# Routing of a mixture of experts in two parts: twelve batches inside the last attention steps, four between shared tiles

**Profile.** The page is one execution under the profiler, slowest core; times in us unless marked ns, Lnnn a source line. Parts: engine busy times, 40 slices in busy tenths (PEclk is TensorE's granted clock), DMA queues, the critical chain, the costliest instruction groups (busy, mean ns, idle before and its releaser), DMA issues.

```text
span 443.0 us, 10073 instructions
## 1 busy us (share of the span) xinstructions
PE 353.6 (80%) x2917; PEld 295.2 (67%) x2918; DVE 286.7 (65%) x1075; ACT 277.9 (63%) x932; POOL 229.7 (52%) x251
## 2 busy tenths in 40 slices
PE   0286766999999999999999968189809999999940
PEld 0285656677777777777776638089809899989930
DVE  2839385877888888888878884745404555555614
ACT  1374594999999999999999834135403444444410
POOL 5024843667777666667664621067750434444430
PEclk9997995999999999999999995579967999999995
DMA  6726292000000000000000000011111221112118
GB/s 184 208 71 195 67 226 36 2 2 1 3 1 0 3 1 1 3 1 2 2 2 1 2 1 0 0 42 57 49 54 37 56 60 54 46 55 59 42 24 268
DMA packets 29190, 21.28 MB, mean 48 GB/s; under 512 B 4288, under 2 KB 26842, under 8 KB 29150
## 3 DMA queue, kind: packets, MB, share of 16 engines
q1 hardware_dynamic: 23392, 14.23, 12.6%
q0 software_dynamic: 2240, 4.23, 2.8%
q10 hardware_dynamic: 3518, 2.33, 1.8%
HBM read 12.95 MB, written 8.21 MB: 48 GB/s over the span
## 4 chain that ended last, share of the span: by engine, by line
PE 72%; DVE 12%; ACT 5%; DMA 4%; issue 4%; POOL 2%; ACTq 0%; POOLq 0%; DVEq 0%
PE bank L1098 56%; PE bank L1095 17%; POOL sent_rows L487 2%; DMA xnT<-result_rows 1%; DMA q_space<-in_L_cond_g_dram 1%; ACT p_space L631 1%; DVE p_space L902 1%; ACT xn L558 1%; DVE p_space L776 1%; DVE norm_in L747 1%; DVE xn L879 1%; DMA sent_rows<-biasm_space,row_index 1%; DVE stat L751 1%; ACT pT L646 0%; DMA result_rows<-oT_space,dest_ring 0%
## 5 line engine op out<-in xcount | busy, mean ns | idle before, releaser
L631 ACT ACTIVATE p_space<-p_space,low 128x129 f32<-128x129 f32 x256 | 99.0, 392 | 1.1 <-DVE low L906 1.1
L456 POOL TENSOR_TENSOR p_space<-p_space,inv 128x516 f32<-128x516 f32 x64 | 67.0, 1047 | 61.6 <-DVE inv L914 61.6
L902 DVE SCALAR_TENSOR_TENSOR p_space<-bank,rn,biasm_space 128x129 f32<-128x129 f32 x256 | 72.1, 345 | 22.6 <-PE bank L1098 22.3
L447 POOL TENSOR_TENSOR biasm_space<-bias,madd 128x516 f32<-128x516 f32 x64 | 75.5, 1191 | 7.3 <-DVE p_space L902 7.3
L493 POOL DMA_INDIRECT result_rows<-oT_space,dest_ring x38 | 37.3, 983 | 62.0 <-DVE dest_ring L1078 62.0
L711 ACT ACTIVATE biasm_space<-bank 128x384 f32<-128x384 f32 x54 | 26.6, 492 | 56.1 <-PE bank L1095 56.1
L631 ACT ACTIVATION_READ_ACCUMULATOR p_space<-p_space,low 128x1 f32 x256 | 48.6, 190 | 0.0
L1098 PE MATMUL bank<-GH,yh 128*128 (+1 forms) x108 | 41.0, 380 | 7.5 <-DVE yl L1049 7.5
L1098 PE MATMUL bank<-DT,biasm_space 128*128 (+1 forms) x324 | 45.6, 278 | 1.3 <-ACT biasm_space L711 1.3
L1095 PE MATMUL bank<-ident,p_space 128*128 128x128 f32 (+1 forms) x272 | 45.9, 285 | 0.4 <-ACT pT L646 0.4
L906 DVE TENSOR_REDUCE low<-p_space 128x4 f32<-128x516 f32 x64 | 44.2, 691 | 2.2
(11 more groups left out here) (211 smaller groups left out, 710.9 us busy)
## 6 DMA issues: line engine op xcount, KB each, us to landing
sent_rows<-fill_row SPq DMA_DIRECT2D x1, 2470.0 KB, 14.4
q_space<-sent_rows SPq DMA_DIRECT2D x38, 65.0 KB, 1.8
xs<-in_x_dram SPq DMA_DIRECT2D x4, 256.0 KB, 6.4
bias<-bias_rows SPq DMA_DIRECT2D x1, 1024.0 KB, 5.9
xn<-result_rows SPq DMA_DIRECT2D x4, 256.0 KB, 5.4
xnT<-result_rows ACTq DMA_DIRECT2D x4, 256.0 KB, 5.9
out_dram<-xs SPq DMA_DIRECT2D x4, 256.0 KB, 2.4
o_space<-in_L_ffn_rd_dram SPq DMA_DIRECT2D x5, 176.0 KB, 4.0
```

The costliest lines, as they stand in the source:

```text
L447: nc.gpsimd.tensor_tensor(biasm[:, b % 2, heads, :], bias[:, heads, :], madd[:, b:b + 1, :].to_broadcast([P, HC, KEYS]), ALU.add).then_inc ...
L456: nc.gpsimd.tensor_tensor(v, v, spread(inv[:, b % 2, heads], KEYS), ALU.mult).then_inc(p_normed, 1)
L631: last = nc.scalar.activation(v, v, ACT.Exp, bias=low[:, b % 2, h:h + 1], accum_out=den[:, b % 2, h:h + 1])
L902: last = nc.vector.scalar_tensor_tensor(Pb[:, q, h, :], src, rn[:, q, h:h + 1], biasm[:, q, h, :], ALU.mult, ALU.add)
```

**Old kernel.**

| what | value |
|---|---|
| median of three runs | 444.87 us (444.44 to 445.14) |
| profiled execution | 444.73 us, span 443.0 us |
| PE busy | 353.6 us (80%) |
| DVE busy | 286.7 us (65%) |
| ACT busy | 277.9 us (63%) |
| POOL busy | 229.7 us (52%) |
| chain that ended last | PE 72%, DVE 12%, ACT 5%, DMA 4%, issue 4%, POOL 2% |

**Task.**

```python
def _L0_cond_ref(x, mask, ...):                 # x: (16, 128, 128)
    ...                                         # norm, q/k/v, l2norm, bias, softmax
    out = out.transpose(0, 2, 1, 3).reshape(b, n, HEADS * DIM_HEAD)
    return ln(out @ Wout, g_out)

def _L0_ffn_ref(x, sg, su, sd, rg, ru, rd, wr, rb):
    H, I, E_ROUTED, TOP_K = (128, 352, 7, 2)
    shared_out = _expert(x, sg, su, sd)         # silu(x @ g.T) * (x @ u.T), then @ d.T
    logits = x @ wr.T + rb
    probs = softmax(logits)
    scores, idx = jax.lax.top_k(probs, TOP_K)
    scores = scores / scores.sum(axis=-1, keepdims=True)
    w = sum(scores[..., None] * one_hot(idx, E_ROUTED), axis=-2)
    out = shared_out
    for e in range(E_ROUTED):
        out = out + w[..., e:e + 1] * _expert(x, rg[e], ru[e], rd[e])
    return out

x = x + _L0_ffn_ref(_L0_cond_ref(x, ...), ...)
```

**Modification.** Batches are in two parts, 0 to 11 and 12 to 15. Statistics are taken with `bn_stats` as each `y` is kept. The first part's root is computed in step 15, its scaling in steps 16 and 17, its transposes and logits in steps 17 and 18, its choice in step 18, its count and ranks after the steps. The second part's choice, ranks and shares are between shared tiles, and so is the table of tiles. The gain `g_out` is multiplied into the gate and up weights and the router weights. Each expert has a region of 2,048 rows in DRAM, so a part's row indices need no other part's totals; unused tiles are skipped by a table of row offsets that SyncE reads, and the region that is filled ahead is 118 tiles in place of 38.

```diff
+    PARTS = (range(0, Y_FIRST), range(Y_FIRST, NB))      # Y_FIRST = NB - 4
-        sent_dram = nc.dram_tensor("sent_rows", (ROUTED * P, ROW), F32, kind="Internal").ap()
+        sent_dram = nc.dram_tensor("sent_rows", (SENT * P, ROW), F32, kind="Internal").ap()
 # weights (ScalarE, and VectorE for the low part)
-                nc.scalar.activation(to, bank[5 + k][:, 0:I], ACT.Copy).then_inc(expert_kept, 1)
+                nc.scalar.activation(to, bank[5 + k][:, 0:I], ACT.Copy, scale=gocol[:, 0:1]).then_inc(expert_kept, 1)
 # keep_y (VectorE, every step)
-                        nc.vector.tensor_copy(y_sb[:, t - 3, :], bank[7][:, 0:D]).then_inc(y_kept, 1)
+                        nc.vector.tensor_copy(y_sb[:, t - 3, :], bank[7][:, 0:D])
+                        nc.vector.bn_stats(y_bst[:, t - 3, :], bank[7][:, 0:D]).then_inc(y_kept, 1)
+                        if t > 3:
+                            gather_y(t - 4)
+            def scale_y(g):
+                for b in range(4 * g, 4 * g + 4):
+                    last = nc.vector.tensor_scalar(y_sb[:, b, :], y_sb[:, b, :], y_mv[:, b, 0:1], ra[:, b:b + 1], ALU.subtract, ALU.mult)
+                last.then_inc(y_normed, 1)
 # step (VectorE)
-                if t == NB + 1:
-                    centre_y(0)
                 scores(0)
                 scores(1)
                 invert(3, 2)
...
+                if t == NB + 1:
+                    dve.wait_ge(router_turned, 1)
+                    nc.vector.tensor_scalar(router_wT[:, 0:NE], bank[2][:, 0:NE], gocol[:, 0:1], None, ALU.mult).then_inc(router_kept, 1)
+                    scale_y(1)
+                    scale_y(2)
+                if t == NB + 2:
+                    choose(0)
                 keep_y()
...
-                if t == NB + 1:
+                if t == NB - 1:
+                    root_y(0)
+                if t == NB:
                     scale_y(0)
-                if t == NB + 2:
-                    gain_y(0)
 # after the steps and between shared tiles (VectorE)
+            mark(0)
+            rank(0)
+            share_out(0)
+            gather_y(NB - 1)
+            root_y(1)
+            scale_y(3)
...
+            def between(u):
+                if u == 1:
+                    choose(1)
+                if u == 2:
+                    mark(1)
+                    rank(1)
+                    share_out(1)
+                if u == 3:
+                    list_tiles(0)
+            run_tiles(dve, step, between)
 # TensorE: in the steps, after them, between shared tiles
+                if t == NB + 1:
+                    pe.wait_ge(biased, NCH * NB)
+                    turn(bank[2][:, 0:NE], router_sb[:, :]).then_inc(router_turned, 1)
+                if t == NB + 2:
+                    logits(1)
+                    logits(2)
                 project()
+                if t == NB + 1:
+                    turn_y(0)
...
                 turn_pn()
+                if t == NB + 1:
+                    turn_y(1)
+                    turn_y(2)
                 mix(2, 2)
+                if t == NB + 1:
+                    logits(0)
...
+            pe.wait_ge(oT_kept, 2 * NB)
+            count(0)
+            turn_y(3)
+            logits(3)
...
+            def between(u):
+                if u == 2:
+                    count(1)
 # SyncE: where a routed tile's rows lie
+            def find_rows(r, n):
+                sp.load(row_regs[0:n], tile_row[0:1, bass.ds(r, n)])
+                return [sp.snap(reg, min_val=0, max_val=(SENT - 1) * P) for reg in row_regs[0:n]]
+            sp.wait_ge(table_made, 1)
             sp.wait_ge(rows_sent, 16 * TOP * NB)
 # GpSimd: the sends
-            for k, made in ((0, send0_made), (1, send1_made)):
-                pool.wait_ge(made, 3)
-                for b in range(NB):
-                    need(pool, down_kept, min((k * NB + b - 6) // 2, NB - 3))
+            for k, batches in enumerate(PARTS):
+                pool.wait_ge(row_index_made, k + 1)
+                for n in range(TOP):
+                    pool.wait_ge(send_made[k][n], 3)
+                    for b in batches:
```

More of the change, by code:

```diff
@@ L66, in adaln_ffn_kernel @@
     NOWHERE = 1 << 20
+    REGION = NB * S
+    SENT = NE * NB + ROUTED - TOP * NB
+    FILLS = 4
     RING = 4
@@ L159, in adaln_ffn_kernel, with rows_in_tile @@
         y_sb = xn
-        y_squares = xnT[:, :].rearrange("p (b d) -> p b d", b=NB)
-        send = (shared(p_space, 0, NB, ROW), shared(biasm_space, BIASM_FREE, NB, ROW))
+        y_bst = stat[:, 4:7, :].rearrange("p a n -> p (a n)").rearrange("p (b n) -> p b n", b=NB)
+        y_mv = stat[:, 7, :].rearrange("p (b n) -> p b n", b=NB)
+        def rows_in_tile(tile, n):
+            return tile[:, :, :].rearrange("p a b -> p (a b)")[:, 0:n * ROW].rearrange("p (b c) -> p b c", c=ROW)
+        send = ((rows_in_tile(bias, Y_FIRST), rows_in_tile(madd, Y_FIRST)),
+                (shared(p_space, 0, NB - Y_FIRST, ROW), shared(p_space, (NB - Y_FIRST) * ROW, NB - Y_FIRST, ROW)))
         whole = (shared(p_space, H * KEYS + (NB + 1) * DH, 2, I), shared(biasm_space, (NB + 1) * 2 * DH, 2, I))
@@ L194, in adaln_ffn_kernel @@
         placed = shared(o_space, 7 * NB * NE, TOP, NB, NE)
-        run_up = shared(o_space, 9 * NB * NE, 2, PAD + NB, NE)
-        tiles_up = shared(o_space, 12 * NB * NE, 2, EPAD + NE)
+        run_up = (shared(o_space, 9 * NB * NE, 2, PADS[0] + Y_FIRST, NE), shared(o_space, 12 * NB * NE, 2, PADS[1] + NB - Y_FIRST, NE))
+        tiles_up = shared(o_space, 13 * NB * NE, 2, EPAD + NE)
+        before = shared(o_space, 14 * NB * NE, P)
+        ones = shared(o_space, 14 * NB * NE + P, P)
         best = sb("best", [P, 2, NB])
@@ L202, in adaln_ffn_kernel @@
         passed = shared(q_space, 0, ROUTED, NE - 1)
-        before = shared(q_space, 2 * P, P)
-        ones = shared(q_space, 3 * P, P)
+        passed_on = shared(q_space, 2 * P, ROUTED, NE - 1)
         tile_float = shared(q_space, 4 * P + RING * ROW + 2 * ROUTED, ROUTED)
@@ L207, in adaln_ffn_kernel @@
         tile_expert = sb("tile_expert", [P, TABLE], I32)
+        tile_skip = shared(q_space, 4 * P + RING * ROW + 3 * ROUTED, ROUTED)
+        skipped = sb("skipped", [P, NE])
+        tile_row = sb("tile_row", [P, ROUTED], I32)
+        eoff = sb("eoff", [P, NE])
         rows_in = shared(q_space, 4 * P, RING, ROW)
@@ L236, in adaln_ffn_kernel @@
         sums_kept, sums_turned = sem("sums_kept"), sem("sums_turned")
-        (rows_filled, rows_sent, sort_consts, load_made, ranks_made, table_made, row_index_made, send0_made, send1_made,
+        (rows_filled, rows_sent, sort_consts, load_made, ranks_made, table_made, row_index_made,
          tile_turned, dest_kept) = (sem(n) for n in (
-             "rows_filled rows_sent sort_consts load_made ranks_made table_made row_index_made send0_made send1_made "
+             "rows_filled rows_sent sort_consts load_made ranks_made table_made row_index_made "
              "tile_turned dest_kept").split())
+        dma_gain, y_gathered = sem("dma_gain"), sem("y_gathered")
+        send_made = [[sem(f"send_made{k}{m}") for m in range(TOP)] for k in range(len(PARTS))]
         rows_loaded = [sem(f"rows_loaded{m}") for m in range(RING)]
@@ L266, in run_steps, with run_tiles @@
                 step(t, t % 2, lambda k, t=t: 0 <= t - k < NB)
+        y_bank = (3, 0, 1, 2)
         def turned_bank(t, c):
             return (5, 0, 1, 2)[c] if t == NB + 1 else 5
-        def run_tiles(eng, step):
+        def run_tiles(eng, step, between):
             def single(u):
@@ L281, in run_tiles @@
                 single(u)
+                between(u)
             with eng.Fori(0, NB // RING - 1) as i:
@@ L343, in _, with load_rows @@
                 load_expert(sp, e, e % len(graw))
[L345 to L349, removed]
+            for k in range(FILLS):
+                tiles = range(k * SENT // FILLS, (k + 1) * SENT // FILLS)
+                sp.dma_start(sent_dram[tiles.start * P:tiles.stop * P, :].rearrange("(t p) c -> p t c", p=P),
+                             fill_row[:, :].unsqueeze(1).to_broadcast([P, len(tiles), ROW])).then_inc(rows_filled, 16)
+            row_regs = [sp.alloc_register(f"row_reg{m}") for m in range(RING)]
+            def find_rows(r, n):
+                sp.load(row_regs[0:n], tile_row[0:1, bass.ds(r, n)])
+                return [sp.snap(reg, min_val=0, max_val=(SENT - 1) * P) for reg in row_regs[0:n]]
+            def load_rows(at, m):
+                sp.dma_start(rows_in[:, m, :], sent_dram[bass.ds(at, P), :]).then_inc(rows_loaded[m], 16)
+            sp.wait_ge(table_made, 1)
             sp.wait_ge(rows_sent, 16 * TOP * NB)
-            for r in range(RING):
-                load_rows(r, r)
+            found = find_rows(0, RING)
+            for m in range(RING):
+                load_rows(found[m], m)
             with sp.Fori(0, (ROUTED - RING) // RING) as i:
+                found = find_rows(RING * i + RING, RING)
```

(209 more changed lines are left out.)

100 lines of the change are left out of this document (29 added, 71 removed).

**Forecast.** TensorE was taken to limit attention (178 of 184 us busy), with a chain of small operations behind it. Earlier first routed tile 15.2 + clock 0.8 - added work 1.5 = 14.5 us, from 444.87 to 430.4 us, range 426.5 to 435.5.

**Effect.** Run time went down by 2.7%.

Median 432.66 us (431.43 to 433.44, four runs) beside 445.0 us for the kernel before (444.44 to 445.25, four runs); ratio 0.9731, 95% interval 0.971 to 0.9751. The gain is 12.3 us where 14.5 was forecast. In the profiled executions the span went from 443.0 to 430.5 us, 12.5 us less: 10.8 of them before the first routed tile starts, 1.7 behind it.

What follows compares the result with a forecast made beforehand.

Steps and rivals of the forecast that it cites:

- routed tiles waited for the sends, not for the shared tiles: Behind attention: TensorE, done with shared tiles at 319.64, idles 13.07 us until 332.71, while GpSimd's 32 sends end at 328.60.
- The second part's choice, ranks and table: Between the first four shared tiles: about 9.5 us of VectorE work, charged as 7 us of stall.
- A TensorE that hasn't idled: At the routed tiles: without 13 us of idle time TensorE starts at a higher clock, 0.8 us gained.
- The first part's choice: In the last attention steps: choice of twelve batches expected to end near 266 us, first send near 272.5.
- This charge: In attention: statistics in every step, root in step 15 and logits ahead of the last projection cost 1.5 us together.
- The count, ranks and shares: Between choice and first send: choice ends near 266, count near 267.5, ranks near 271, first send near 272.5 us.
- From the first send to the first routed tile: Sends run from 272.5 to 313 us, land near 315; the load of rows puts the first routed tile near 317.5.
- The way to the other side: If added VectorE work delayed 16 steps by 0.5 us and address reads 38 routed tiles by 0.3 us: time 449.8 us.

**Why the prediction was nearly right, and which term was too small.**

**Main cause of the result.** The change starts the first send of rows at 277.33 us in place of 289.20. The sends are a chain of 32 at 1.27 us on GpSimd, and routed tiles can't start before the last has landed; with them starting 11.9 us earlier the first routed tile came 10.8 us earlier (321.87 beside 332.71). With the sends alone held back until both parts' row indices were made, and the shared tiles as early as in the changed kernel, the kernel took 452.9 us, slower than the 444.14 us of the kernel before on the same chip. So the gain comes from the early sends.

The first send gained 11.9 us and the first routed tile only 10.8. Most of the rest is between the landing of the last send and that tile: 1.83 us before (330.88 to 332.71), 2.80 after (319.07 to 321.87), as SyncE now reads row addresses first (the read alone took 0.50 us).

**The sum in steps.**

- That routed tiles waited for the sends, not for the shared tiles: right. Their wait shrank from 13.07 to 0.95 us.
- The second part's choice, ranks and table, made by VectorE between the first four shared tiles, were forecast to hold the tiles up for 7 us: measured 7.4 (37.2 us for the shared tiles in place of 29.85). It wasn't waiting alone: TensorE idled 4.5 us there, and its busy time grew from 29.8 to 32.7 us. From 287.71 to 295.71, around its first two longer waits, it was granted 0.85 and 0.73 of the clock in two stretches of 4 us; before, the same stretches behind the first shared tile had 0.99 and 1.00. Shared tiles and sends now end within a microsecond of each other: the tiles at 320.92, the first routed row tile ready at 321.87. By this trace shorter sends alone would bring at most 0.95 us, and shorter shared tiles alone nothing.
- A TensorE that hasn't idled was forecast to give 0.8 us: measured 1.7 us behind the start of the routed tiles (110.29 us from there to the end before, 108.63 after). The clock granted over the first 12 us rose from 0.77 to 1.00. The term had the right sign and half the size.
- The first part's choice was forecast to end near 266 us and the first send near 272.5, with 1.5 us charged apart for the statistics, the first part's root and the logits in the attention steps, so 267.5 and 274 in effect. The choice ended at 271.88 and the first send came at 277.33. **This charge is the step that failed**, and it was a matter of size: 5.9 us of delay at the choice where 1.5 was charged, for which the forecast gave no working. The statistics per step were free, but in the last three steps the copy of batch 15's output moved 8.1 us later, counted from batch 12. The other kernels ran on a chip where the kernel before took 444.14 us and the changed one would take 432.2 by its ratio. Leaving out the root of the first part's variances alone gave 427.41 us there and brought the first send 5.0 us nearer to batch 12. Moving that root to the end of the following step, with nothing left out, gave 427.5 us. With three quarters of the first part's transposes and logits left out the kernel took 430.22 us, and the first send came 2.4 us nearer.

**Where luck helped.** The total missed by only 2 us because other terms made up for that charge. The count, ranks and shares from the end of the choice to the first send were forecast at 6.5 us and took 5.45. From the first send to the first routed tile the forecast had 45.0 us, 1.5 more than the 43.5 of the kernel before and without a reason given; it took 44.5. And TensorE gave back 0.9 us more than forecast behind it. So 4.4 us too little charged, less 1.05, 0.5 and 0.9, leaves the 2.0 us by which the span's gain fell short (12.5 for 14.5).

**Why the root was dear.** It is 12 operations of some 0.2 us, 2.4 us in sum, on an engine that was busy only 147.67 of 184 us (80%) in the attention steps before the change. But it was put between the norms and the scores of batch 15, and in that stretch VectorE is what the others wait for: the scores started at 247.53 us where they had started at 243.20, ScalarE idled 5.34 us and GpSimd 5.77. Moved to where VectorE had no scores left, nearly the whole cost went away.

**Why 4.2 us and not 2.4.** The root held VectorE from 243.19 to 247.42 us. Two operations of the root ran while GpSimd had a tensor-by-tensor product or sum under way, and ended just behind it: 1.06 and 1.11 us in place of 0.17, so 1.8 us of the 4.2. By the Trainium skill, page "SBUF — State Buffer", section "SBUF: two separate sides", VectorE and GpSimd share a port pair by an exclusive lock, a VectorE operation with two SBUF inputs meets it against a GpSimd operation that reads SBUF, and whoever starts second fully blocks. The trace agrees: a VectorE operation with two SBUF inputs that started at 243.36, 0.01 us behind one of GpSimd that ended at 244.40, ended at 244.42, while the next operations, with GpSimd idle, took 0.17 us each. No run here moved the collision alone, so its 1.8 us are read from the trace and not isolated.

**The way to the other side.** A delay of each step by the statistics, and of each routed tile by the address read, did not happen in sum (the forecast had put up to 8 and 11.4 us on them): steps stayed 12.0 us apart up to batch 12, and in the running stream four routed tiles take 9.2 us in both kernels (the VectorE operation that writes `yl`, once per tile, four tiles apart: 347.24 and 356.42 before, 347.24 and 356.44 after). Only the first routed tile paid for the address read, in the 1 us named above.

What stays open: of the 8.1 us that batch 15's copy moved, the root accounts for 4.8 and the transposes and logits left out for 2.4, each measured with the other in place; the last 0.9 us were not isolated. The trace offers a candidate: in step 18 this copy now stands behind the first part's choice on VectorE, and it started at 271.80 us, 1.3 us after TensorE had finished what it reads (270.48); before, the two were 0.1 us apart. That the whole 1.7 us behind the first routed tile is the clock isn't shown either, as no run changed the idle time alone.

**What to carry to other kernels.**

When work behind a phase feeds a serial chain of transfers, put the part that starts the chain first, even if it lengthens the phase: here 8 us more attention bought a first send 12 us earlier. The mean busy share of an engine (VectorE at 80%) says nothing on where in a step its idle time lies; hang added work behind the last operation that others wait for, in the step where that engine has least to make. And when two chains end together, as the sends and the shared tiles do now, look for savings ahead of both.

**What was not expected of the hardware.**

- A small VectorE operation (128x12, 0.17 us) took 1.06 and 1.11 us beside GpSimd work. The kernel before has it too: the same operation of the norms took 1.22 and 1.06 us in two of its 16 steps, and 0.18 in the median; the second of these started at 66.59, 0.01 us behind a GpSimd product of 1.05 us.
- TensorE lost more by idling than its wait: after 13.07 us of it 0.77 of the clock was granted over the next 12 us, after 18.51 us 0.76, after 0.95 us 1.00. From the first routed tile to the end it took 110.3, 111.2 and 108.6 us. Between the first two, 5.4 us more of waiting went with 0.9 us more behind it.
- A fill of 118 tiles in place of 38 (four transfers, in pairs of 23.2 and 18.5 us in the median) ran beside attention without moving its 12.0 us per step.
